# Moving three pieces of work by one slot in a software-pipelined decoder block: A's value products, B's maxima, A's normalisation

**Trace summary.** The page is one execution under the profiler, slowest core; times in us unless marked ns, Lnnn a source line. Parts: engine busy times, 40 slices in busy tenths (PEclk is TensorE's granted clock), DMA queues, the critical chain, the costliest instruction groups (busy, mean ns, idle before and its releaser), DMA issues.

```text
span 1010.8 us, 36954 instructions
## 1 busy us (share of the span) xinstructions
PE 814.7 (81%) x14483; PEld 632.1 (63%) x14483; DVE 648.0 (64%) x1784; ACT 582.0 (58%) x1185; POOL 597.1 (59%) x761
## 2 busy tenths in 40 slices
PE   4788888888788788788787777698889998899891
PEld 3556666666566566565565555587767777777770
DVE  1346787777777777685665775567855555556673
ACT  3568886776776676675664553453245554555450
POOL 5566757668668668666655653435435555555552
PEclk9899999998988988988897776699899999999996
DMA  9211110210210210210210201401122222225665
GB/s 238 50 45 45 45 45 24 58 53 24 63 47 24 66 48 25 61 51 18 63 47 24 63 12 38 124 23 38 30 73 77 72 76 75 72 75 151 200 186 163
DMA packets 95751, 68.48 MB, mean 68 GB/s; under 512 B 9392, under 2 KB 87739, under 8 KB 95584
## 3 DMA queue, kind: packets, MB, share of 16 engines
q1 hardware_dynamic: 84304, 47.88, 18.3%
q0 software_dynamic: 8640, 16.93, 4.8%
q10 hardware_dynamic: 2640, 1.31, 0.4%
HBM read 42.99 MB, written 24.02 MB: 66 GB/s over the span
## 4 chain that ended last, share of the span: by engine, by line
PE 49%; DVE 20%; issue 14%; ACT 8%; POOL 7%; DMA 1%; another core or an unknown queue 1%; SPq 0%; POOLq 0%; ACTq 0%; DVEq 0%
PE bank L838 7%; PE pair_x L820 6%; PE bank L669 4%; PE pair_x L652 4%; DVE Ex L1334 3%; DVE mx L1330 3%; PE bank L488 3%; PE pair_x L563 3%; PE bank L806 3%; PE bank L598 2%; PE bank L740 2%; PE pair_x L728 2%; PE pair_y L728 2%; PE pair_y L820 2%; POOL mixed L1241 2%
## 5 line engine op out<-in xcount | busy, mean ns | idle before, releaser
L1241 POOL DMA_INDIRECT mixed<-f_y,f_x x142 | 138.0, 972 | 135.3 <-ACT f_y L1060 79.2
L1163 POOL DMA_INDIRECT routed<-c_row,c_idx x128 | 127.5, 996 | 41.1 <-issue 41.1
L652 PE MATMUL pair_x<-con,Ex 128*128 128x128 f32 x512 | 80.7, 309 | 28.6 <-ACT Am L923 23.1
L1120 POOL TENSOR_TENSOR Qblk<-qT,con 128x512 f32<-128x512 f32 x64 | 66.8, 1049 | 54.9 <-DVE qT L1290 54.6
L838 PEld LDWEIGHTS bank<-Qblk,Am 128*128 128x128 f32 x568 | 80.7, 191 | 26.4 <-issue 19.1
L669 PEld LDWEIGHTS bank<-Cblk,ExT 128*32 128x32 f32 x4096 | 53.9, 120 | 65.5 <-issue 63.1
L838 PE MATMUL bank<-Qblk,Am 128*128 x568 | 91.8, 284 | 2.1 <-ACT f_y L1060 1.1
L669 PE MATMUL bank<-Cblk,ExT 128*32 128x18 f32 x4096 | 66.3, 195 | 32.2 <-issue 30.6
L652 PEld LDWEIGHTS pair_x<-con,Ex 128*128 128x128 f32 x512 | 66.2, 160 | 35.3 <-issue 30.0
L923 ACT ACTIVATE Am<-pair_x 128x1024 f32<-128x1024 f32 x64 | 64.9, 1014 | 37.1 <-PE pair_x L563 31.6
L958 ACT COPY ExT<-pair_x 128x1024 f32<-128x1024 f32 x64 | 64.5, 1007 | 37.4 <-PE pair_x L652 37.0
(11 more groups left out here) (210 smaller groups left out, 2158.8 us busy)
## 6 DMA issues: line engine op xcount, KB each, us to landing
f_x<-routed SPq DMA_DIRECT2D x142, 65.0 KB
ctxD<-in_ctx SPq DMA_DIRECT2D x32, 256.0 KB, 4.4
ctxP<-in_ctx SPq DMA_DIRECT2D x16, 256.0 KB, 3.4
maskB<-in_mask_BxS_if SPq DMA_DIRECT2D x16, 256.0 KB, 4.5
Cblk<-mixed SPq DMA_DIRECT2D x16, 256.0 KB
Kblk<-mixed SPq DMA_DIRECT2D x16, 256.0 KB
block_out<-X SPq DMA_DIRECT2D x11, 256.0 KB
mixed<-f_y,f_x POOLq DMA_INDIRECT x142
```

Source lines behind the costliest of these rows:

```text
L652: ins = pe.transpose(banks[s][:, rp * P:(rp + 1) * P], Ex[:, j % 2, rp // 2, s, rp % 2 * 2:rp % 2 * 2 + 2, :] .rearrange("p r n -> p (r n) ...
L1120: return pool.tensor_tensor(dst[:, j, :, :, :], both.to_broadcast([P, 2, RH, T]), rows, ALU.mult)
L1163: pool.indirect_dma_start(routed[:, :], bass.IndirectOffsetOnAxis(ap=c_idx[:, par, t, n:n + 1], axis=0), c_row[:, par, t, n, :], None, bou ...
L1241: pool.indirect_dma_start(mixed[:, :], bass.IndirectOffsetOnAxis(ap=f_x[:, u, D + 1:D + 2].bitcast(I32), axis=0), f_y[:, u, :], None, boun ...
```

**Timings so far.**

- device time, 3 runs: median 1006.99 us (1001.91 to 1008.02)
- profiled execution: 1012.72 us, its span 1010.8 us
- busy over the span: PE 81%, PEld 63%, DVE 64%, ACT 58%, POOL 59%
- 300 to 400 us (steps): PE 80.86 us, DVE 72.48, POOL 73.16, ACT 67.11
- 700 to 1011 us (routed tiles): PE 260.10 of 311 us
- chain of waits, whole span: PE 49%, DVE 20%, issue 14%, ACT 8%, POOL 7%
- granted PE clock: 0.90 at 300 to 400 us, 0.95 at 700 to 1011 us

**Task.**

```python
# A: linear attention, 16 heads of 8 features, causal
q, k = phi(rope(xn @ Wq.T)), phi(rope(xn @ Wk.T));  v = xn @ Wv.T      # phi = elu + 1
num = q_t @ sum_{u<=t} k_u v_u ;  den = max(q_t . sum_{u<=t} k_u, 1e-6)
x = x + (num / den) @ Wo.T
# B: cross attention, q = xn, k = v = ctx, same heads
x = x + softmax(where(mask == 0, -1e9, q @ k.T / sqrt(8))) @ v
# C: a shared SwiGLU expert and the top 2 of 8 routed experts (128 -> 256 -> 128)
p2, e2 = top_k(softmax(xn @ gate_w.T), 2);  w = p2 / (sum(p2) + 1e-5)
x = x + swiglu(xn, shared) + sum_n w_n * swiglu(xn, expert e2_n)
```

**Patch.** On PE, the value products of A (Am times Vblk) of quarter j no longer follow the transposes of B's probabilities in quarter j; they are done in quarter j+1, ahead of the transposes. The last quarter's fall into the next step. On DVE, B's maxima and subtraction go from the second half of a quarter to the front of its first half, and A's two divisions move one half quarter later, the first of them behind B's statistics. On ACT, A's normalisation of group s+2 goes from the end of k = 4 to k = 5, behind the evacuations of that half quarter and the exponentials.

```diff
 # PE
                         a_project_v(f)
+                    last_a, last_aj = pair_before(a, j)
+                    if on(last_a):
+                        a_values(last_a, last_aj, par if j else odd)
                     if on(last_b):
                         b_probs_T(last_b, last_j, a, j)
                     if j == (1 if s_is_last(s) else 2) and on(d):
                         c_positions(d, h)
                     shared(s, 2 * j)
 
-                    if on(a):
-                        a_values(a, j, par)
                     if j == 0 and on(f):
 # ACT
                         b_exp(b, j)
+                    if k == 5 and on(e):
+                        a_norm(e)
...
-                    if k == 4 and on(e):
-                        a_norm(e)
 # DVE
-                    if k % 2 and on(b):
+                    if k % 2 == 0 and on(b):
                         b_shift(b, j)
                     if k == 0 and on(h):
+                        b_context(h, odd)
+                    if k == 1 and on(h):
                         a_divide(h, 1)
-                        b_context(h, odd)
...
-                    if k == 4 and on(a):
+                    if k == 5 and on(a):
                         a_divide(a, 0)
```

**Effect.** Run time went up by 4.2%.

The changed kernel takes 1052.64 us (median of 10 runs, 1037.32 to 1060.56) where the kernel before takes 1004.96 us (10 runs beside them, 999.41 to 1013.6): the ratio is 1.0421, with a 95% interval of 1.0362 to 1.0479. That ratio is of fast runs alone (half of the changed kernel's ten lie over 1.5% above its fastest and are left out); the medians themselves stand at 1.047. The profiled execution took 1047.18 us with a span of 1045.3 us, 34.5 us above the span before.

What follows compares the result with a forecast made beforehand. The kernel was taken as bound by the interlock of the engines' fixed orders, no engine full. Removed waits of 2.7 us a step, less 1.8 coming back, left 0.9 over 14 steps: 1007 - 12 = 995 us, range 980 to 1009.

Steps and rivals of the forecast that it cites:

- PE's wait for the maxima: PE before B's next scores, until DVE has subtracted the maxima: 6.9 us in 200 us, removed by starting the maxima with their scores.
- PE's wait for A's evacuation: PE before the transposes of B's probabilities, until ACT evacuates A's scores: 7.7 us in 200 us, filled by A's value products.
- The second quarter (PE's own work) and the third (DVE's chain, whose sum stays): Second: PE's work and fetching; third: DVE's residual, statistics, maxima and positions; both should keep their length.
- Normalisation ahead of A's last evacuation: On ACT, A's normalisation of 1.63 us precedes the evacuation of A's last scores, making the transposes up to 1.6 us later.
- The strongest way to a loss: Normalisation and maxima delay A's features, logits, softmax and next first evacuation 1 us beyond the gain: 1021 us; slower, chance 0.15.

**Why the prediction was wrong.**

The prediction was 995 us, faster, with a range of 980 to 1009; the kernel takes 1052.64 us against 1004.96, slower by 4.2% as the ratio 1.0421 has it. A step is one turn of the pipeline, which the kernel does with A and B both at work 14 times; it has four quarters, in each of which PE computes scores of A and of B.

The main cause of what was measured, shown for about half of the loss, is B's maxima at the front of the second quarter. There they wait for PE's scores, which come late, and then the maxima and the subtraction, 1.23 us each, stand ahead of rotation, B's division and C's statistics on DVE. The statistics begin 8.37 us behind the quarter's first scores instead of 5.84. C's norm, A's evacuation behind it on ACT, and PE follow late. PE stands 28.6 us over the run before the transposes of C's norm, where it stood 0.0 us before. With these maxima alone put back the wait is 2.0 us, the third quarter falls from 9.62 to 7.72 us (7.92 before), and the ratio falls from 1.0421 to 1.0208. That is about half of the loss. The other half was not isolated.

- PE's wait for the maxima goes. Right: it was 6.9 us in 200 us, and no such wait is left among the waits of after.
- The value products fill PE's wait for A's evacuation. Wrong: that wait went from 7.7 to 10.0 us in 200 us. The products do lie in front of the transposes, but the evacuation comes later than they end, held up on ACT by C's norm (third quarter) and A's normalisation (last quarter).
- The second quarter (PE's own work) and the third (DVE's chain, whose sum stays) keep their length. This is the step that failed. The sum of DVE's work stayed, but what the third quarter waits for is one result in the middle of it, C's statistics, and these now come 2.53 us later. The rotation, which had run while the scores were on their way, now runs behind the maxima too, and DVE stands idle in its place (5.14 us in the step shown). The third quarter grew by 1.70 us and the last by 0.37, while the first and second together changed by -0.21 us; the step grew by 39.61 - 37.74 = 1.87 us in place of shrinking by 0.9.
- Normalisation ahead of A's last evacuation costs up to 1.6 us. Seen in the last quarter, which takes 8.08 us with it put back and 8.94 without. But moving it did not cost time on the whole: put back alone it made the changed kernel slower, 1.0662 of the kernel before, as the third quarter went to 11.21 us and the first to 12.80. There the normalisation stands ahead of the evacuation of C's transposes, for which PE then waits 6.8 us in 200 us (4.2 us in the kernel before). That run's granted clock was lower too, 0.887 against 0.908.
- The strongest way to a loss was delay of A's features, the logits and the softmax, for 1021 us. The outcome was on that side, by another way. With the maxima of the last quarter, which hold up the features, put back alone, the kernel was no faster: 1.0538 of the kernel before.
- Not in the sum at all: POOL's scatters. They follow the router's weights and slow PE's small products (one burst took 4.39 us in place of 0.74). The loss does not need them: with the scatters replaced by POOL arithmetic in both kernels the change still cost 40.6 us.

What stays open is the other half. In the profiled pair the kernel with only those maxima put back needs 37.60 us a step, like before, though it is 2.1% slower in the timed runs; the profiled execution of before, 1012.72 us, was one of its longer ones, so that pair of traces understates the difference. A's normalisation was tried for that half and isn't it: put back together with those maxima it left the ratio at 1.0241.

One candidate shows in the traces and was not tested. With A's value products moved, PE stops in the middle of bursts of value products while no scatter is being issued. Counting stops of over 0.7 us in the 14 steps, there are 8 after the change (14.9 us in all) and 11 with the second quarter's maxima put back (20.0 us). Each of the eight kernels with the products moved has 6 to 12 of them; the three that have the products in their old place (the kernel before, the same without scatters, and the one with the maxima and divisions alone moved) have none. Each stop ends 1.2 to 1.7 us after a transfer of 16,384 bytes on the instruction queue q8 has landed. The waits of PE before A's value products, 200 to 400 us (us, times, longest), show the stops together with shorter ones; first before, then after, then with the second quarter's maxima put back:

```profile
PE bank L598 <- issue: 3.3, 9, 0.5
...
PE bank L598 <- issue: 10.6, 17, 2.5
...
PE bank L598 <- issue: 15.0, 22, 2.7
```

That these stops lie on the path that sets the step, and so hold the other half, is not shown. The other maxima and the divisions were not settled either.

**What to carry to other kernels.**

On an engine that takes its work in order, moving an operation forward is free only if its input is there by then and nobody is waiting for what it passes; otherwise everything that it passed comes later. So before moving one, read from the trace what the engine does while that input is still on its way, and follow who needs those results: here a wait of PE of 1.3 us at most was exchanged for one of 2.7 us. An unchanged sum of an engine's work doesn't settle it, since others wait for single results in it. Pieces of a schedule can't be priced one at a time: the maxima and divisions moved alone measured 1083.75 us, dearer than all three parts together (1052.64).

**What the runs showed of the hardware.**

PE's bursts of small products are slowed by POOL's scatters. In the timeline of the kernel before, a burst with scatters running broke into pieces and took from 312.92 to 317.31 us, and one without took 0.74 us:

```profile
312.92 0.31 PE L669 MATMUL bank<-Cblk,ExT 128*32 128x18 f32 x14
313.59 0.26 PE L669 MATMUL bank<-Cblk,ExT 128*32 128x18 f32 x5 [0.36 <-issue]
314.35 0.25 PE L669 MATMUL bank<-Cblk,ExT 128*32 128x18 f32 x3 [0.50 <-issue]
315.09 0.28 PE L669 MATMUL bank<-Cblk,ExT 128*32 128x18 f32 x5 [0.49 <-issue]
316.55 0.76 PE L669 MATMUL bank<-Cblk,ExT 128*32 128x18 f32 x37 [1.18 <-issue]
...
325.61 0.74 PE L669 MATMUL bank<-Cblk,ExT 128*32 128x18 f32 x64
```

With POOL arithmetic in place of the scatters no burst of that kernel was over 1.43 us. How a scatter slows PE isn't shown. The Trainium skill, "SBUF — State Buffer", section "SBUF: two separate sides", says that PE never waits on anyone at the on-chip memory's ports; no run here shows what else would hold it.

The end of a burst in the trace isn't always its end. In the second quarter after the change PE's last score product is recorded as over at 336.95 us, but ACT, which reads pair_x, starts at 339.83 and DVE, which reads pair_y, at 339.99 us, when PE's stream goes on. The Trainium skill, "Perfetto Trace Analysis", section "Tensor Engine Instruction (MATMUL, LD_WEIGHTS)", says that PE's end times are estimated from the instruction's size and a delay of the on-chip memory. The trace agrees, with about 3 us between the recorded end and the first reader; what took these 3 us isn't shown.
